# Statistics three samples ahead, the end of the scan reordered, and routing weights turned by VectorE in 32x32 blocks

**Profile.** One profiled execution on the slowest core, in us unless ns is written; L12 is line 12 of the kernel. 1 busy time (PEld: TensorE's weight loads), 2 busy tenths in 40 slices (PEclk: granted clock), 3 DMA queues, 4 the chain that ended last, 5 costly groups with the idle time before them and its releaser, 6 DMA issues.

```text
span 384.1 us, 6177 instructions
## 1 busy us (share of the span) xinstructions
PE 364.5 (95%) x1754; PEld 285.4 (74%) x1754; DVE 283.1 (74%) x770; ACT 247.1 (64%) x469; POOL 250.8 (65%) x287
## 2 busy tenths in 40 slices
PE   8369999989999999999999999999999999999995
PEld 5244587766868878878888888888878887888883
DVE  5898467466799669676966895598669866967663
ACT  4799766456947675857686577647575757655551
POOL 4687866537968666765766586568656856666562
PEclk9859999999999999999999999999999999999999
DMA  7792000000786951892399039914971695189401
GB/s 224 150 191 42 1 2 0 2 2 14 201 177 156 211 107 34 203 213 51 68 222 208 18 85 222 181 28 106 216 152 29 162 210 102 34 198 212 85 0 30
DMA packets 27627, 43.70 MB, mean 114 GB/s; under 512 B 2813, under 2 KB 8128, under 8 KB 27592
## 3 DMA queue, kind: packets, MB, share of 16 engines
q1 hardware_dynamic: 26856, 42.10, 52.2%
q10 hardware_dynamic: 736, 1.18, 1.0%
HBM read 40.64 MB, written 2.64 MB: 113 GB/s over the span
## 4 chain that ended last, share of the span: by engine, by line
PE 82%; ACT 5%; DVE 3%; issue 2%; POOL 1%; POOLq 0%; DVEq 0%; ACTq 0%
PE bank L1524 23%; PE bank L1526 22%; PE bank L1525 22%; ACT xn_all L662 2%; PE bank L1459 2%; PE bank L1508 2%; PE bank L1407 2%; ACT h_all L654 2%; PE bank L1429 1%; PE bank L1435 1%; PE bank L1412 1%; PE bank L1520 1%; PE bank L1365 1%; PE bank L1544 1%; PE bank L1500 1%
## 5 line engine op out<-in xcount | busy, mean ns | idle before, releaser
L590 POOL TENSOR_TENSOR act_lo<-gu_raw,act_hi 128x512 fp32r<-128x512 f32 x127 | 164.7, 1304 | 89.6 <-ACT act_hi L774 82.4
L1179 DVE TENSOR_TENSOR bank<-gu_raw,bank 128x512 f32<-128x512 f32 x125 | 86.2, 691 | 62.5 <-ACT gu_raw L781 34.8
L774 ACT ACTIVATE act_hi<-gu_raw 128x512 fp32r<-128x512 f32 x128 | 80.4, 628 | 55.2 <-DVE gu_raw L1200 45.3
L781 ACT ACTIVATE gu_raw<-bank 128x512 f32<-128x512 f32 x128 | 75.2, 588 | 45.4 <-PE bank L1526 45.2
L1524 PE MATMUL bank<-h_hi,w_hi 128*128 128x512 f32 x254 | 103.6, 408 | 0.7 <-DVE gu_raw L1200 0.6
L1526 PE MATMUL bank<-h_hi,w_lo 128*128 128x512 f32 x254 | 100.7, 396 | 0.0
L1525 PE MATMUL bank<-h_lo,w_hi 128*128 128x512 f32 x254 | 100.5, 396 | 0.0
L1524 PEld LDWEIGHTS bank<-h_hi,w_hi 128*128 128x128 f32 x254 | 47.9, 188 | 13.2 <-DVE gu_raw L1200 1.6
L1526 PEld LDWEIGHTS bank<-h_hi,w_lo 128*128 128x128 f32 x254 | 47.8, 188 | 11.4
L1525 PEld LDWEIGHTS bank<-h_lo,w_hi 128*128 128x128 f32 x254 | 47.8, 188 | 9.8
L1524 PE MATMUL bank<-act_hi,w_hi 128*128 128x512 f32 x128 | 51.1, 399 | 0.1
(11 more groups left out here) (197 smaller groups left out, 510.1 us busy)
## 6 DMA issues: line engine op xcount, KB each, us to landing
scan_in<-kept_w SPq DMA_DIRECT2D x16, 512.0 KB, 13.1
route_own<-kept_w SPq DMA_DIRECT2D x16, 512.0 KB, 14.0
x_all<-kept_w SPq DMA_DIRECT2D x14, 512.0 KB, 6.0
rows_room<-kept_w SPq DMA_DIRECT2D x14, 512.0 KB, 9.8
gu_raw<-_L_ffn_gate_up_proj_dram SPq DMA_DIRECT2D x4, 512.0 KB, 9.6
rows_room<-kept_w SPq DMA_DIRECT2D x8, 256.0 KB, 7.5
out_dram<-dn_raw SPq DMA_DIRECT2D x15, 128.0 KB, 2.3
x_all<-in_L_attn_x_dram ACTq DMA_DIRECT2D x8, 128.0 KB, 4.8
```

Source lines behind the costliest of these rows:

```text
L590: g.tensor_tensor(act_lo[:, p % 4, :], act4[:, p % 4, :], act_hi[:, p % 4, :].bitcast(F32), ALU.subtract).then_inc(lo_done, 1)
L774: a.activation(act_hi[:, slot, :], act4[:, slot, :], ACT.Identity).then_inc(hi_done, 1)
L781: a.activation(silu_g[:, q % 3, :], bank[:, GATE_B[p % 2], :], ACT.Silu).then_inc(silu_done, 1)
L1179: v.tensor_tensor(bank[:, UP_B[p % 4], :], silu_g[:, q % 3, :], bank[:, UP_B[p % 4], :], ALU.mult).then_inc(gated_done, 1)
```

**Timings so far.**

| What | Before |
|---|---|
| median of 3 runs | 385.86 us (385.84 to 385.87) |
| time of the profiled execution | 385.85 us |
| its span in the profile | 384.1 us |
| mean granted TensorE clock | 0.982 |
| TensorE busy | 364.5 us (95%) |
| VectorE busy | 283.1 us (74%) |
| ScalarE busy | 247.1 us (64%) |
| GpSimd busy | 250.8 us (65%) |
| mean DMA rate | 114 GB/s |

**Reference program.**

```python
def step(h, inp):                       # the recurrence, 512 steps of state (8, 16)
    d_t, b_t = inp
    h_new = jnp.tanh(h * d_t @ A + b_t)
    return (h_new, h_new)

# attn part: xn = layernorm(h) * gamma + beta; delta = sigmoid(xn @ w_delta + b_delta)
#            B_t = xn @ w_in + b_in; gate = sigmoid(xn @ w_gate + b_gate)
#            y = (hs @ C) * gate;  returns y + h
# ffn part, T tokens, 32 routed experts + 8 zero experts, top 6 of 40:
logits = x @ classifier_weight.T
scores = jax.nn.softmax(logits, axis=-1)
_, topk_idx = jax.lax.top_k(scores + e_score_correction_bias[None, :], K)
topk_w = jnp.take_along_axis(scores, topk_idx, axis=1) * SCALE
w_full = jnp.zeros((T, E_T), jnp.float32).at[jnp.arange(T)[:, None], topk_idx].add(topk_w)
out0 = x * w_full[:, E_R:].sum(axis=-1, keepdims=True)
# per routed expert: out += w_full[:, e, None] * (silu(x @ Wg.T) * (x @ Wu.T)) @ Wd.T

mod = (_silu(L0_c) @ L0_wmod).reshape(L0_c.shape[0], 6, 1, -1)     # sa, ca, ga, sb, cb, gb
h = _layernorm(x) * (1 + ca) + sa
x = x + ga * attn(h)
h = _layernorm(x) * (1 + cb) + sb
x = x + gb * ffn(h)
```

**Modification.** The routing weights of samples 1 to 7 are no longer turned by four TensorE transposes and copied by ScalarE. VectorE transposes the 128 x (4 x 32) weights in blocks of 32x32, four DMAs (one for each 32 partitions) put the blocks in order in DRAM, and a fifth writes the row of the zero experts from a 128 x 4 column tile. Sample 0 goes the old way.

In the normalizations VectorE makes the first statistics three samples ahead of the modulation, where it was two, takes the second statistics of a sample through to the moments at once, waits for the input of one sample instead of two, and does the splitting of the gate's bias (which stood at its start) after the last sample's normalization; the held gates 0 and 1 take the bias row unsplit. Half of the held gate 2 moves behind the first scan product, with one filler matmul (keep_warm) left out before it and one behind it. In the scan GpSimd's residual work loses its last part, which comes after the first rstd of the expert stage. At its end the verdict's product comes ahead of the last gates, one piece of statistics ahead of the verdict, and the first z ahead of the sum of sample 1.

Left out of the diff are declarations, the waits for each input's semaphore, and blocks that only move.

```diff
-        N_X = 4
+        QUAD = 32
+        TURNED = 16 * (1 + P // QUAD)
+        def kept(n):
+            return 16 + TURNED * n
+        N_X = 2
...
         RES_FULL = 2
-        RES_IN_SCAN = RES_FULL + 2 * (B - RES_FULL) - 1
+        RES_IN_SCAN = RES_FULL + 2 * (B - 1 - RES_FULL)
+        RES_ALL = RES_IN_SCAN + 2
         Y0_B = (3, 6, 5)
         N_IN_SCAN = SWEEP_STEPS - 3
...
             def spread_weights(n, par):
-                sp.wait_ge(weight_t_done, n + 1)
-                sp.dma_start(kept_w[par], weight_t).then_inc(weight_kept, 16)
-                sp.wait_ge(weight_kept, (n + 1) * 16)
+                if n == 0:
+                    sp.wait_ge(weight_t_done, 1)
+                    sp.dma_start(kept_w[par], weight_t).then_inc(weight_kept, 16)
+                else:
+                    sp.wait_ge(weight_done, n + 1)
+                    for quad in range(P // QUAD):
+                        to = kept_w[par, 1:1 + E_R, :].rearrange("e (j q t) -> q e j t", j=NT, q=P // QUAD)[quad]
+                        sp.dma_start(to, weight_turned[quad * QUAD:(quad + 1) * QUAD, :, :]).then_inc(weight_kept, 16)
+                    sp.dma_start(kept_w[par, 0, :].rearrange("(j t) -> t j", j=NT), weight[:, :, 0], allow_slow_non_contiguous=True).then_inc(weight_kept, 16)
+                sp.wait_ge(weight_kept, kept(n))
                 for g in range(PAIRS // GROUP):
                     wait(sp, act_done, (n - 1) * PAIRS + GROUP * (g + 1))
...
                 for half in range(2):
-                    step += 1
-                    pool.wait_ge(step_in, min(step, SWEEP_STEPS))
-                    residual(b, 256 * half, 256)
-                for half in range(2):
                     if b == B - 1 and half == 1:
                         break
                     step += 1
-                    pool.wait_ge(step_in, min(step, SWEEP_STEPS))
+                    pool.wait_ge(step_in, step)
+                    residual(b, 256 * half, 256)
+                for half in range(2):
+                    if b == B - 1:
+                        break
+                    step += 1
+                    pool.wait_ge(step_in, step)
                     residual_add(b, 256 * half, 256)
             def prepare_x1(n):
                 if n == B - 1:
-                    pool.wait_ge(res_done, RES_IN_SCAN + 1)
+                    pool.wait_ge(res_done, RES_ALL)
                 pool.wait_ge(v_done, n + 1)
                 g.tensor_tensor(h_all[:, n, :, :], v_t[:, :, :], h_all[:, n, :, :], ALU.add).then_inc(x1_done, 1)
...
+            pool.wait_ge(z_done, 1)
+            residual(B - 1, 256, 256)
+            residual_add(B - 1, 0, 256)
             prepare_lo(0, 0)
             prepare_rstd(1)
...
+            def step(b, par):
+                dve.wait_ge(z1_done, b + 1)
+                v.scalar_tensor_tensor(out=h_all[:, b, :, :], in0=row(R_CA1, b), scalar=1.0, in1=h_all[:, b, :, :],
+                                       op0=ALU.add, op1=ALU.mult).then_inc(h_chain, 1)
+                dve.wait_ge(h_chain, b + 1)
+                v.tensor_tensor(h_all[:, b, :, :], h_all[:, b, :, :], row(R_SA, b), ALU.add).then_inc(h_done, 1)
+                dve.wait_ge(h_done, b + 1)
+                spread(lambda j: h_all[:, b, j, :], stats2[:, par], spread2)
+                dve.wait_ge(spread2, b + 1)
+                wait(dve, shape2, b - 1)
+                moments(1, par, stats2, moments2)
+            def look_ahead(b, par):
+                dve.wait_ge(in_x[b], 16 * N_X)
+                spread(lambda j: x_all[:, b, j, :], stats1[:, par], spread1)
+                dve.wait_ge(spread1, b + 1)
+                wait(dve, shape1, b - 1)
+                moments(0, par, stats1, moments1)
+            for b in range(AHEAD):
+                look_ahead(b, b % 2)
+            dve.wait_ge(mod_mm, 1)
...
+            for b in range(B):
+                if b == 2:
+                    dve.wait_ge(rows_act, 4)
+                step(b, b % 2)
+                if b + AHEAD < B:
+                    look_ahead(b + AHEAD, (b + AHEAD) % 2)
...
-            def scale(b, par, has_last):
-                if has_last:
-                    dve.wait_ge(spread2, b)
-                dve.wait_ge(z1_done, b + 1)
-                v.scalar_tensor_tensor(out=h_all[:, b, :, :], in0=row(R_CA1, b), scalar=1.0, in1=h_all[:, b, :, :],
-                                       op0=ALU.add, op1=ALU.mult).then_inc(h_chain, 1)
-                if has_last:
-                    moments(1, 1 - par, stats2, moments2)
-            def shift(b, par, has_ahead):
-                if has_ahead:
-                    dve.wait_ge(spread1, b + 3)
-                dve.wait_ge(h_chain, b + 1)
-                v.tensor_tensor(h_all[:, b, :, :], h_all[:, b, :, :], row(R_SA, b), ALU.add).then_inc(h_done, 1)
-                if has_ahead:
-                    moments(0, par, stats1, moments1)
-            def spread_h(b, par):
-                dve.wait_ge(h_done, b + 1)
-                spread(lambda j: h_all[:, b, j, :], stats2[:, par], spread2)
-            def step(b, par, has_last, has_ahead):
-                scale(b, par, has_last)
-                if has_ahead:
-                    dve.wait_ge(in_x[(b + 2) // 2], 16 * N_X)
-                    spread(lambda j: x_all[:, b + 2, j, :], stats1[:, par], spread1)
-                shift(b, par, has_ahead)
-                spread_h(b, par)
-            dve.wait_ge(rows_act, 2)
...
             dve.wait_ge(y_mm, 1)
             first_v(slice(2, 4), Y0_B[-1]).then_inc(v_done, 1)
+            dve.wait_ge(x1_part, 2)
+            first_stats(slice(1, 2))
             dve.wait_ge(verdict_mm, 1)
             v.tensor_copy(again[:, :], bank[0:1, SCAN[0], 0:1]).then_inc(verdict, 1)
             dve.wait_ge(v_done, 1)
             first_x1(slice(2, 4)).then_inc(x1_done, 1)
-            dve.wait_ge(x1_part, 2)
-            first_stats(slice(1, 2))
             dve.wait_ge(x1_done, 1)
             first_stats(slice(2, 4)).then_inc(var3_done, 1)
             dve.wait_ge(verdict, 1)
...
             def prepare_weights(n):
                 after(n)
-                wait(dve, weight_mm, n)
+                if n == 1:
+                    dve.wait_ge(weight_mm, 1)
                 mark(v.scalar_tensor_tensor(out=weight[:, :, 1:1 + E_T], in0=score[:, :, :], scalar=ROUTE_SCALE,
                                             in1=chosen[:, :, :], op0=ALU.mult, op1=ALU.mult))
                 after(n)
                 if isinstance(n, int) and n == 0:
                     v.tensor_copy(first_w, weight[:, :, 1:3].unsqueeze(3).broadcast_to([P, NT, 2, INNER])).then_inc(first_made, 1)
+                if n > 0:
+                    dve.wait_ge(weight_kept, kept(n - 1))
+                    v.transpose(weight_turned[:, :, :], weight[:, :, 1:1 + E_R])
                 v.tensor_reduce(weight[:, :, 0], weight[:, :, 1 + E_R:1 + E_T], AX, ALU.add).then_inc(weight_done, 1)
                 assert at[0] == PRE, at[0]
...
             dve.wait_ge(held_gate, 3)
             dve.wait_ge(x1_done, 1)
             prepare_v(1)
-            dve.wait_ge(res_done, RES_IN_SCAN)
-            dve.wait_ge(v_done, 2)
-            v.tensor_tensor(h_all[:, 1, :, :], v_t[:, :, :], h_all[:, 1, :, :], ALU.add).then_inc(x1_done, 1)
             dve.wait_ge(rstd3_done, 1)
             for j in range(NT):
                 done = v.tensor_scalar(z[:, j, :], x1_first[:, j, :], rs3[:, j:j + 1], mr3[:, j:j + 1], ALU.mult, ALU.add)
                 if j % 2:
                     done.then_inc(z_done if j == 3 else z_half, 1)
+            dve.wait_ge(res_done, RES_IN_SCAN)
+            dve.wait_ge(v_done, 2)
+            v.tensor_tensor(h_all[:, 1, :, :], v_t[:, :, :], h_all[:, 1, :, :], ALU.add).then_inc(x1_done, 1)
             dve.wait_ge(side_gate, N_GATES)
             dve.wait_ge(stats3_done, 1)
...
-            def hold_gate(b):
+            def hold_gate(b, tiles=range(NT)):
                 to = bank[:, HELD_B[b], :]
-                mm(to, ones3[:, :], bg_rows[:, :].unsqueeze(1).broadcast_to([3, NT, P]), start=True, stop=True)
-                for j in range(NT):
+                if b < 2:
+                    mm(to, ones_col[0:1, 0:1].broadcast_to([1, P]), bg3[0:1, :].unsqueeze(1).broadcast_to([1, NT, P]), start=True, stop=True)
+                else:
+                    pe.wait_ge(bg_done, 1)
+                    mm(to, ones3[:, :], bg_rows[:, :].unsqueeze(1).broadcast_to([3, NT, P]), start=True, stop=True)
+                for j in tiles:
                     done = mm(to[:, j * P:(j + 1) * P], xn_all[:, b, j * P:(j + 1) * P], wg_sb[:, :],
                               start=False, stop=True, skip_group_check=True)
-                done.then_inc(held_mm, 1)
-            pe.wait_ge(bg_done, 1)
+                if NT - 1 in tiles:
+                    done.then_inc(held_mm, 1)
+            pe.wait_ge(w_pad_done, 1)
+            pe.wait_ge(in_bg, 16)
             for b in range(B):
```

(28 more changed lines are left out.)

**Estimate beforehand.** TensorE was taken to set the time in the expert stage, ScalarE in the layer-norm stage once its stream has no gaps. 3.1 + 3.0 + 0.4 + 0.3 = 6.8 us, a little lost, gave 379.5 us, range 377.8 to 382.3.

**Outcome.** Change in run time: +6.6%.

The changed kernel takes 411.2 us (median of 4 runs, 410.18 to 413.81) against 385.87 us, a ratio of 1.066 (95% interval 1.062 to 1.071). A gain of 6 us was forecast; it lost 25 us.

A forecast was written before the change was run, and what follows sets the result against it.

The forecast's parts named there:

- The loads of the weights have several microseconds in hand, so no new stall: Expert stage: weights ready earlier than before, their loads several microseconds ahead of the next batch's need; no new stall expected.
- the strongest way to a slower kernel: Expert stage: weights written in 128- and 4-byte runs land late, TensorE stalls 1.5 us in seven batches, about 390 us; slower 0.05.
- TensorE saves 3.1 us without its transposes: Expert stage: four turning matmuls of 0.44 us leave TensorE's chain for seven of eight batches, 3.1 us.
- Normalizations and the way to the first scan product, 3.0 us faster: Layer-norm stage to first scan step: 2.2 + 0.6 + 0.5, less 0.3 for half a gate in a scan step.
- the 2.2 us forecast: Layer-norm stage: with three samples of statistics ahead, the first sample's second normalization starts at about 16 us, not 18.18 us.
- The gap that was to close: End of the normalizations: ScalarE's 0.58 us idle before the seventh sample closes when its moments are computed at once; 0.6 us.
- the 0.5 us forecast: Before the first scan step: half of the held gate and the filler matmul leave the way, 0.5 us.
- half a gate in the first step: Scan: half a gate put into a scan step was to cost 0.3 us.
- The scan, 0.4 us faster for want of the slow add: End of the scan: residual work leaves, so a VectorE add of 0.71 us beside a GpSimd multiply speeds up; 0.4 us.
- The verdict and z first, 0.3 us: End of the scan: verdict read before the last gate work, first z before another sample's sum; 0.3 us, partly taken back.

**Why the prediction was wrong.**

The main cause is the write of the zero experts' row to DRAM as 512 single 4-byte elements, once for each of seven samples. It is reported done 8.7 us after its issue, where a write of whole rows needs 1.3 us, and the loads of the next sample's routing rows wait for it. VectorE then waited 31.1 us for those rows and the expert stage grew from 298.5 to 320.3 us. With that row alone turned in blocks and written in runs of 128 bytes, all else as in the change, the wait was 1.3 us and the kernel took 385.66 us instead of 411.2 us, 25.5 us less. With TensorE turning the weights and only this row written in 4-byte elements it took 427.0 us (one run), against 389.81 us with whole rows. Beside it, the bias splitting in its new place cost some 4.5 us.

- **The loads of the weights have several microseconds in hand, so no new stall.** This is the step that failed. The prediction weighed how early the weights are ready, and put the time for the five small DMAs to be reported done at nothing. The time in hand was there: in one sample the last write was issued by 158.57 us, and loads started by 164.0 us would have been in time (VectorE wanted the rows at 171.5 us, and they came 7.5 us after the start of their loads). But the loads started at 167.05 us only. The path it named as the strongest way to a slower kernel was the right one, with a chance of 0.05, but its price, given without a working, was 1.5 us a sample and 390 us in all. The 4-byte row cost 25.5 us, 3.6 us a sample: 17.9 us of stalls of TensorE and 7.6 us of products at a lower granted clock (0.98 in place of 1.00 in the expert stage). The prediction also held the runs of 128 and of 4 bytes to be one risk; those of 128 bytes cost nothing that can be seen.
- **Where the 8.7 us go.** In that sample the DMA engines moved nothing between 160 and 164 us, while the write was still unreported. The Trainium skill, page "DMA: Bandwidth & Descriptors", section "Anatomy of one DMA — SWDGE (gpsimd) path", says of DMAs issued by GpSimd that the semaphore is raised only when the last byte is confirmed in the target memory, and that this can be surprisingly long for HBM. The trace agrees that such a delay can be long, here on SyncE's queue, with at least 7 us between the last packets and the loads; that it is the confirmation which is late, it doesn't show. The Trainium skill, section "Rules for kernel authors" of the same page, says that a last dimension that isn't contiguous becomes one descriptor per element. The trace agrees, with packets from 27,627 to 35,046, about 1,060 more a sample, close to 512 of 128 bytes and 512 of 4. The Trainium skill, section "Specifications" of that page, has read-modify-write below 512 bytes. No run here shows that, and by it alone runs of 128 and 16 bytes would suffer too, while they were reported after 1.3 and 1.0 us. What the memory does with the 4-byte writes stays open, and also whether their number or their length decides.
- **TensorE saves 3.1 us without its transposes.** Right, and a little small: with the row in blocks the expert stage took 294.8 us where it had taken 298.5 us, 3.7 us less, and from the kernel with TensorE's transposes put back to the one with the row in blocks the time fell by 4.1 us (389.81 to 385.66 us). The block transpose took 0.31 us on VectorE, and TensorE is not seen to wait for it. The Trainium skill, "VectorE: DVE Perf Modes", section "The three transpose paths", has 311 ns for 128x128 in bf16. The trace agrees, with 313 ns in float32.
- **Normalizations and the way to the first scan product, 3.0 us faster.** Wrong, in two ways. First, the bias splitting was taken as moved to where it costs nothing. There it ran beside GpSimd's 512-column residual operations, and single instructions on 3 partitions (the first cast and subtraction) went from 0.21 and 0.28 us to 1.26 and 1.37 us; the block took 6.0 us instead of 2.0 us, the scan's inputs queued behind it, and TensorE waited 3.0 us for the bias rows. With it put back at the start (beside TensorE's transposes in both cases) the kernel went from 389.81 to 385.27 us. The run shows the price of the place; that GpSimd slows the instructions is read from the trace. The Trainium skill, "GPSIMD Engine Reference", section "Specifications", says that GpSimd shares its SBUF interfaces with VectorE and that instructions with two SBUF inputs or in a two-port mode contend. The trace agrees, as each of the block's four slow instructions ends within 0.15 us of one of GpSimd's. Second, even then the first scan product came at 46.42 us instead of 47.24 us, 0.8 us and not 3.0. Three samples of statistics ahead did start the second normalizations 1.7 us earlier (16.45 instead of 18.18 us), near the 2.2 us forecast. But at the end, where two samples' second statistics follow each other on VectorE, its modulation and GpSimd's small operations met (0.64 and 0.73 us instead of 0.2 us), ScalarE idled 1.00 us ahead of its sixth normalization, and its seventh started at 39.66 us, where it had started at 39.86 us. The gap that was to close had come back one sample earlier, so of the 2.2 + 0.6 us forecast 0.2 us were left. From there to the first scan product it took 6.76 us instead of 7.38 us, 0.6 us less, near the 0.5 us forecast. That the meeting on VectorE and GpSimd is the cause is read from the trace; it was not tried alone.
- **The scan, 0.4 us faster for want of the slow add.** The add went from 0.71 to 0.29 us as said, but the scan gained nothing by it: in the kernel before it ended at 75.60 us, when the tanh that the next scan input needs had itself ended at 75.52 us. From the first scan product to the start of the last tanh it took 29.2 us before and 29.7 us with the bias block early; half a gate in the first step cost 0.5 us, 0.2 us more than said.
- **The verdict and z first, 0.3 us.** Right, and too small: from the start of the last tanh to the first expert product it took 9.15 us before and 8.26 us with the bias block early, 0.9 us less. In the profiled execution of the changed kernel 1.6 us were lost again there, as its 24 short products took 4.52 us instead of 2.92 us, at a granted clock of 0.62; no run shows why.

Without the two faults the sum was nearly true: with the row in blocks and the bias block early the kernel took 380.82 us, against 379.5 us forecast for the whole change. Part of that is luck, as errors offset each other: the terms measured 3.7 us for 3.1, 0.8 us for 3.0, a loss of 0.5 us for a gain of 0.4, and 0.9 us for 0.3.

**What to carry to other kernels.**

Before one DMA is split into several, look at the shortest run that each writes to DRAM, and give a write that others wait for its own price, from the queue's wait for it and not from its bytes: 2 KB in 4-byte elements held the queue 8.7 us, the same 2 KB in 16-byte runs 1.0 us. A transpose of blocks on VectorE can make the runs long enough even for a single row. Small VectorE instructions moved "out of the way" must not land beside long GpSimd instructions: in this kernel a block of seven of them cost 4.5 us.

**What the runs showed of the hardware that was not expected.**

- A DMA's packets can be over while it is unreported for at least 7 us: 512 writes of 4 bytes to one 2 KB row. 128 writes of 16 bytes, and 16 of 128 bytes, showed nothing of it.
- A VectorE cast of 3 x 128 elements took 1.26 us beside a GpSimd multiply of 1.28 us, and 0.21 us alone.
- Twenty-four short products ahead of the experts took 4.5 us at a granted clock of 0.62 in the profiled executions of some kernels and 2.92 us in those of others with the same code in that place.
